# A fused decoder layer: where the maxima and the turned maxima of cross attention stand in the order of work, and which row transfers they wait for

**Profile.** The page is one execution under the profiler, slowest core; times in us unless marked ns, Lnnn a source line. Parts: engine busy times, 40 slices in busy tenths (PEclk is TensorE's granted clock), DMA queues, the critical chain, the costliest instruction groups (busy, mean ns, idle before and its releaser), DMA issues. The chain is left out here.

```text
span 1430.6 us, 24375 instructions
## 1 busy us (share of the span) xinstructions
PE 1179.7 (82%) x9267; PEld 565.7 (40%) x9267; DVE 1003.6 (70%) x2028; ACT 738.9 (52%) x1533; POOL 515.9 (36%) x289
## 2 busy tenths in 40 slices
PE   5768898899999866789899999989998999684444
PEld 3522223343223354344444444444444443462232
DVE  6679988788876275577675766757685762386978
ACT  3136777677777754124444435444444455247762
POOL 8000000000000061035766676666767689310004
PEclk9869999999999996899999999999999999897976
DMA  3710003030000060530403213130404005200001
GB/s 107 162 51 2 1 1 49 2 46 4 1 1 2 2 223 30 161 71 14 116 24 83 45 60 80 60 80 14 126 14 116 24 1 230 60 1 0 0 1 59
DMA packets 34490, 76.06 MB, mean 53 GB/s; under 512 B 5241, under 2 KB 17951, under 8 KB 33990
## 3 DMA queue, kind: packets, MB, share of 16 engines
q1 hardware_dynamic: 34182, 74.23, 18.8%
q0 software_dynamic: 192, 0.27, 0.2%
HBM read 47.10 MB, written 27.37 MB: 52 GB/s over the span
## 5 line engine op out<-in xcount | busy, mean ns | idle before, releaser
L1262 POOL TENSOR_TENSOR total<-total,xprobs 128x1410 f32<-128x1410 f32 (+12 forms) x160 | 399.9, 2500 | 233.9 <-ACT xprobs L1323 229.0
L1323 ACT ACTIVATE xprobs<-psum 128x193 f32<-128x193 f32 (+5 forms) x560 | 224.1, 429 | 326.1 <-PE psum L1497 174.1
L533 DVE TENSOR_REDUCE mx<-psum 128x2 f32<-128x1024 f32 (+3 forms) x320 | 327.9, 1062 | 67.8 <-PE psum L584 36.9
L514 ACT ACTIVATE probs<-psum 128x512 f32<-128x512 f32 (+3 forms) x640 | 295.8, 537 | 146.4 <-PE psum L630 87.1
L1382 DVE CUSTOM_DVE_ANT_0 xjunk<-psum,contraction_rows 128x512 f16<-128x512 f32 (+3 forms) x448 | 239.0, 583 | 70.0 <-PE psum L1447 38.7
L625 PE MATMUL psum<-contraction_rows 64*128 64x512 f16 (+3 forms) x640 | 174.9, 354 | 24.1 <-ACT probs L514 14.0
L1474 PE MATMUL psum<-xprobs,v_st 128*64 128x193 f32 (+5 forms) x1120 | 181.0, 438 | 8.7 <-ACT xprobs L1323 8.2
L1442 PE MATMUL psum<-KHL,QHH 128*128 128x512 f16 (+3 forms) x448 | 146.8, 348 | 30.7 <-DMA middle<-xdense_qk 17.3
L576 PE MATMUL psum<-contraction_rows 64*128 64x512 f16 (+3 forms) x640 | 147.0, 365 | 28.8 <-DVE mx L533 25.8
L1492 PE MATMUL psum<-QHH,KHL 128*128 128x193 f16 (+5 forms) x560 | 164.9, 300 | 3.1 <-ACT xprobs L1323 2.9
L1493 PE MATMUL psum<-contraction_rows,middle 128*128 128x193 f16 (+5 forms) x560 | 163.6, 296 | 0.0
(11 more groups left out here) (200 smaller groups left out, 1580.2 us busy)
## 6 DMA issues: line engine op xcount, KB each, us to landing
xdense_qk<-middle SPq DMA_DIRECT2D x32, 400.2 KB, 4.0
QHH<-xdense_qk SPq DMA_DIRECT2D x16, 400.2 KB, 7.1
KHL<-xdense_qk SPq DMA_DIRECT2D x16, 400.2 KB, 7.1
contraction_rows<-dense_qk SPq DMA_DIRECT2D x48, 128.0 KB
contraction_rows<-att_x SPq DMA_DIRECT2D x5, 800.5 KB, 8.2
contraction_rows<-xdense_qk SPq DMA_DIRECT2D x8, 400.2 KB, 10.1
middle<-xdense_qk SPq DMA_DIRECT2D x8, 400.2 KB, 11.3
att_x<-middle SPq DMA_DIRECT2D x7, 448.0 KB, 3.1
```

Source lines behind the costliest of these rows:

```text
L514: nc.scalar.activation(probs[:, i % SETS, j, q0:], s_ps(n)[:, q0:], ACT.Exp, scale=1.0 / SELF_ONE).then_inc(exp_done, 1)
L533: nc.vector.tensor_reduce(mx[c][:, j:j + 2, t, i], pair(n)[:, :, 0:keys], AX, ALU.max).then_inc(aux_used, 1)
L1262: nc.gpsimd.tensor_tensor(total[0:rows, c, :, q0:n], total[0:rows, c, :, q0:n], probs[0:rows, i % SETS, :, q0:n], ALU.add).then_inc(sum_do ...
L1323: nc.scalar.activation(probs[0:rows, i % SETS, h, lo:hi], s_ps(n)[0:rows, 0:hi - lo], ACT.Exp, scale=1.0 / XONE).then_inc(exp_done, 1)
```

**Old kernel.**

| | before |
|---|---|
| median of 3 runs | 1437.96 us |
| the profiled execution, its own time | 1432.44 us |
| its span in the trace | 1430.6 us |
| mean granted TensorE clock | 0.939 |
| TensorE (PE) busy | 1179.7 us, 82% |
| VectorE (DVE) busy | 1003.6 us, 70% |
| ScalarE (ACT) busy | 738.9 us, 52% |
| GpSimd (POOL) busy | 515.9 us, 36% |

**Computes.**

```python
b, n, _ = x.shape                      # 1, 2048
m = cond.shape[1]                      # 1601
scale = DH ** (-0.5)                   # 16 heads of 64
q = (x @ Wq).reshape(b, n, H, DH).transpose(0, 2, 1, 3)
kv = cond @ Wkv
k, v = jnp.split(kv, 2, axis=-1)
...
dots = jnp.einsum('bhid,bhjd->bhij', q * scale, k)
dots = jnp.where(mask[:, None, None, :], dots, neg)
causal = jnp.triu(jnp.ones((n, m), dtype=bool), k=m - n + 1)
dots = jnp.where(causal[None, None, :, :], neg, dots)
attn = jax.nn.softmax(dots, axis=-1)
out = jnp.einsum('bhij,bhjd->bhid', attn, v)
return out.transpose(0, 2, 1, 3).reshape(b, n, INNER) @ Wo + bo
```

**Modification.** The values of pair 0 take a place in the head between the projections of pair 0 and those of pair 1 (from -1.67, where they began at -1.25). The maxima of chunk 0, for pairs 2 and later, have the places p - 0.79 to p - 0.56 instead of p - 0.82 to p - 0.57. The "shift" item is no longer the last of the spread group: it stands at the group's end, and for pairs 1 and later 0.014 of a turn behind it. The first four row transfers (the high parts in QHH, both parts in KHL) count on a semaphore of their own; the maxima wait for these four alone, and the first score tile of a chunk waits for the other two (QL, KM) as well.

```diff
--- before.py
+++ after.py
@@ -1089,10 +1089,12 @@
     for p in range(XP):
         start = p - 2 if p != 1 else -1.6
         spread([(k, p, n) for k in "qk" for n in range(np_)], start + 0.03, start + 0.9 if p > 1 else start + 0.3)
-        start = p - 1 if p else -1.3
-        spread([("v", p, n) for n in range(nv)], start + 0.05, start + 0.85 if p else start + 0.3)
-        spread(cross_items(p, 0) + [("shift", p, 0)], *((p - 0.82, p - 0.57) if p != 1 else SECOND[0]))
-        spread(cross_items(p, 1) + [("shift", p, 1)], *((p - 0.52, p - 0.04) if p > 1 else SECOND[1] if p else FIRST_LATE))
+        start = p - 1 if p else -1.72
+        spread([("v", p, n) for n in range(nv)], start + 0.05, start + 0.85 if p else start + 0.1)
+        for c, (a, b) in enumerate(((p - 0.79, p - 0.56) if p != 1 else SECOND[0],
+                                    (p - 0.52, p - 0.04) if p > 1 else SECOND[1] if p else FIRST_LATE)):
+            spread(cross_items(p, c), a, b)
+            items.append((turn * (b + (0.014 if p else 0.0)), ("shift", p, c)))
         for c, end in ((0, p + first), (1, p + 1)):
             sums = [("sum", p, c, i) for i in range(len(pieces(XQS[c][1])))]
             spread(sums, end + 0.09, end + 0.18)
@@ -1153,7 +1155,7 @@
         shift_out = sem("shift_out")
         shift_in = sem("shift_in")
         dense_out = sem("dense_out")
-        rows_in = sem("rows_in")
+        high_rows_in, rows_in = sem("high_rows_in"), sem("rows_in")
         inverse_guess = sem("inverse_guess")
         ln_done = sem("ln_done")
         newton = sem("newton")
@@ -1179,11 +1181,13 @@
                     if p >= 2:
                         sp.wait_ge(s_ready, tiles_until[sets_until(p - 2, 1) - 1])
                     if p:
-                        sp.wait_ge(rows_in, 96 * p)
-                    for tile, half, part in ((m.QHH, 0, 0), (m.KHL, 0, 2), (m.KHL, 1, 3), (m.QHH, 1, 0),
-                                             (m.QL, 0, 1), (m.KM, 0, 2)):
+                        sp.wait_ge(high_rows_in, 64 * p)
+                        sp.wait_ge(rows_in, 32 * p)
+                    for tile, half, part, arrived in ((m.QHH, 0, 0, high_rows_in), (m.KHL, 0, 2, high_rows_in),
+                                                      (m.KHL, 1, 3, high_rows_in), (m.QHH, 1, 0, high_rows_in),
+                                                      (m.QL, 0, 1, rows_in), (m.KM, 0, 2, rows_in)):
                         sp.dma_start(tile[XD * half:XD * half + XD, p % 2, :, 0:SX],
-                                     d.xdense[p % 2, part].rearrange("(h d) q -> d h q", h=2)).then_inc(rows_in, 16)
+                                     d.xdense[p % 2, part].rearrange("(h d) q -> d h q", h=2)).then_inc(arrived, 16)
 
                 def shift_row(p, c):
                     q0, n = XQS[c]
@@ -1437,7 +1441,7 @@
                     elif it[0] == "max":
                         _, _, c, t, h, k0, keys, i = it
                         if (c, t, h, i) == (0, 0, 0, 0):
-                            pe.wait_ge(rows_in, 96 * (p + 1))
+                            pe.wait_ge(high_rows_in, 64 * (p + 1))
                         rows = key_rows(t)
                         last = nc.tensor.matmul(bank[0:rows, 0:keys], m.QHH[:, side, h, P * t:P * t + rows],
                                                 m.KHL[:, side, h, k0:k0 + keys], start=True, stop=True)
@@ -1486,6 +1490,7 @@
                     keys, cols = slice(P * kt, P * kt + rows), slice(qa + lo, qa + hi)
                     out = s_ps(n)[0:rows, 0:hi - lo]
                     if kt == 0:
+                        pe.wait_ge(rows_in, 32 * (p + 1))
                         pe.wait_ge(shift_in, 16 * (2 * p + c + 1))
                     if n >= SRING:
                         pe.wait_ge(exp_done, n - SRING + 1)
```

**After the run.** Change in run time: -0.67%.

| | before | after |
|---|---|---|
| median | 1437.63 us (4 runs, 1435.97 to 1440.01) | 1427.09 us (4 runs, 1425.70 to 1428.49) |
| ratio, 95% interval | | 0.9933 (0.9916 to 0.9950) |
| the profiled execution | 1432.44 us | 1427.35 us |
| its span | 1430.6 us | 1425.5 us |
| mean granted TensorE clock | 0.939 | 0.938 |

What follows compares the result with a forecast made beforehand. Cross attention was taken as bound by TensorE, busy 65.27 of 71 us in one pair's stretch. Idle time of 12, 6 and 3 us sums to 21; less a quarter, about 16 us, giving 1422 us, between 1411 and 1435.

Steps and rivals of the forecast that it cites:

- Rows, 12 us: First maxima of six pairs: waiting for four of six transfers and starting later takes 12 of 14.6 us of waiting.
- The quarter taken off for such waits: Cross attention: a quarter off the 21 us sum, for crowded items, VectorE's three-bank ring and waits reappearing, leaving about 16 us.
- The other half of the step: First maxima starting 0.03 of a turn (about 2 us) later help take 12 us off the wait for rows.
- The feared delay of the transfers: Transfer queue: the later shift delays the next pair's row transfers by over a microsecond, so not all the row wait goes.
- Transposes, 6 us: Transposes waiting 7.4 us for VectorE's reduction of the maxima: 0.014 of a turn, about 1 us, later saves 6 us.
- Head, 3 us: Head: pair 0's values fill pair 1's 4.75 us projection stop; with four of six rows, maxima start perhaps 3 us earlier.
- The other side: Every pair's maxima: held-back transfers and crowding cost 1.5 us a pair over the saving, about 1448 us; slower, chance 0.06.

**Why the prediction was right, and where it was wrong.**

The change was forecast at 1422 us, 1411 to 1435, and took 1427.1. The direction and the range held. The terms of the sum, 12 us for the rows, 6 for the transposes and 3 for the head, did not hold one by one.

**The main cause.** The kernel is faster because the maxima of the next pair no longer wait for the fifth and sixth row transfer. With that alone, all places as before, it took 1426.6 us against 1437.7, all of the gain. With every place of the change but the wait for all six, it took 1453.3 against 1437.2. Taken together, the later places add nothing to the separate wait (1427.1 against 1426.6) and cost 16 us without it.

**Rows, 12 us.** The step was that the wait for rows goes and the kernel shortens by it. The wait did go, from 14.6 to 2.6 us. But over five pairs it had been 9.6 us, and with the separate wait alone only 3.7 us of time came of it (3.0 in the full change). Before, TensorE stood idle for rows during part of an addition of GpSimd. With the rows there it fills the three banks of its ring and waits for VectorE, which is held at a small subtraction until that addition ends (796.39 and 796.18 us in one pair): 1.17 us a pair in place of 1.94, with the separate wait alone, and 7.6 us over the five pairs of the full change, from 1.9. The mechanism was right and the term too large. The quarter taken off for such waits was meant for this and was too little. The last part of the stage gave 3.7 us, where the wait for rows was 4.93 us and is 2.64.

The other half of the step, that starting 0.03 of a turn (about 2 us) later takes part of the wait, failed. With chunk 1's transposes late in both kernels, the later place brings the first maxima 0.8 us later behind the issue of the sixth transfer (8.57 against 7.74 us), but chunk 1's late transposes, whose wait stood ahead of them, had brought them earlier by more (from 9.64 to 7.74 us, both with the separate wait alone otherwise); before the change it was 9.77 us. So with all six transfers to wait for, the wait for rows grew from 9.6 to 15.1 us over the five pairs. The feared delay of the transfers by over a microsecond was 0.25 us: in the same pair the sixth is issued 16.76 us after the write-out, from 16.51.

**Transposes, 6 us.** The step "another 0.014 of a turn covers nearly each" failed. It holds for chunk 1, whose wait of 1.06 us a pair is gone. It missed that the order at chunk 0 changes too. The last maxima of chunk 0 now stand behind the first sum of the pair in work, and VectorE has to finish that sum's inverse first. So the next pair's values wait 1.00 us or more a pair for it and the transpose up to another 1.00, where there was no wait before. Over the five pairs: 5.3 us gone at chunk 1, 4.4 at the transposes and 5.6 at the values come. With chunk 0 left as it was, and only chunk 1's transpose late beside the separate wait, the kernel took 1413.3 us, 13 us less than with the separate wait alone. So chunk 1's transpose was worth twice the term, and chunk 0's places took all of it back: two kernels that differ in them alone took 1413.3 and 1427.8 us. The other way round, the change with both transposes back in their places took 1450.7 us, since the wait of 1.06 us at chunk 1 is back and at chunk 0 TensorE stands still for 2.83 us behind the sum and runs on at a granted clock of 0.63.

**Head, 3 us.** The step was that the values of pair 0 fill a stop of 4.75 us and that with four of six rows the first maxima start perhaps 3 us earlier. The stop became 1.88, and the first maxima started 3.3 us earlier after the write-out is issued (18.48 against 21.80 us). Most of it is again the four-of-six wait: with the values back in their old place it is 18.87. At pair 2's projections 1.1 us of it is left, where the separate wait alone had brought 4.1 us to there. The forecast's size was about right for the first maxima, but not for what reaches the end.

**Luck in the total.** The forecast was 16 us and the gain 10.5. That it came within the range rests on a gain of some 13 us at chunk 1 and a loss of as much at chunk 0, and the prediction had neither of this size.

**The other side.** The strongest way to a slower kernel was given as crowded maxima and held-back transfers, 1448 us. It did not come: the transfers were held back by 0.25 us. But a slower kernel was nearer than its chance of 0.06 says: take away the late transposes or the separate wait, and the kernel takes 1450.7 or 1453.3 us.

**What stays open.** The traces show 7.8 us in the stage, the times 10.5. Executions of before took 1432.4 to 1443.8 us, and the longer ones mostly had a lower mean granted clock (0.925 at 1443.8, 0.941 at 1434.1), where the changed kernel kept within 1425.7 to 1428.5. That in the longer ones a row wait is followed by a lower clock, as it was when all six were waited for, would explain it; both traces of before are of short executions, so it isn't shown. Of the 13 us of chunk 1's late transpose the traces show 10.6 in the stage. Its vanished wait and the smaller waits at the maxima and exponentials cover 9.1 of the 11.3 us over the five pairs, and the head is 3.0 us longer in that kernel; why is not shown.

**What to carry to other kernels.**

Before counting a wait as gain, look at what the other engines do during it: a wait that covers another one gives back only the difference. Two waits in one chain don't add up either: taking the first away brings the engine to the second earlier. When items go through one queue in one order, moving an item changes what it stands behind on every engine; write out the new order around each engine's longest item, here the sum with its round trip to ScalarE, before moving anything by a hundredth of a turn. Waiting for the transfers that an instruction reads, and not for the whole set, needs no new place.

**What the runs showed of the hardware.**

- A VectorE instruction can be held for as long as a GpSimd one runs. The subtraction of 193 columns, whose line's shortest instruction took 0.353 us, took 2.97 us when issued 0.14 us after a GpSimd addition of 2.90 us, and the scaling of 12 columns took 1.11 instead of 0.17 us; both ended within 0.21 us of the GpSimd instruction's end. By the Trainium skill, page "SBUF — State Buffer", section "Who interferes with whom", VectorE and GpSimd share one pair of ports: a tensor_tensor with both inputs in SBUF contends with a GpSimd instruction that reads SBUF, a tensor_scalar in a two-port mode contends with GpSimd, and the one that was issued second is blocked until the first is done. The ends of the instructions here agree with that; that the scaling ran in a two-port mode is not shown by them.
- A short stop of TensorE can cost more than itself. After idle times of 3.02 and 2.83 us the mean granted clock of the next 3.6 and 4.4 us was 0.62 and 0.63, a mixture of the two levels of 1.2 and 2.4 GHz; 24 matmuls of 128 columns behind the stop of 2.83 us took 2.38 us instead of 1.51. After 2.71 and 2.92 us elsewhere, and after every row wait of up to 2.38 us in the trace before, it stayed at 1.00. So the length of the stop alone does not tell what it costs. The Trainium skill, page "TensorE: Matmul & The Clock Gate", section "What's actually happening", has the clock set to one of two levels by how busy the engine has been; that it fell right behind the stops agrees.
- The fourth of the six row transfers landed by 788.1 us in the kernel at 1413.3 us, 8.9 us after the sixth was issued; the sixth has a median of about 11.6 us from issue to landing in the trace of the changed kernel. The gap of some 2.7 us (11.6 - 8.9) is an estimate of what the separate wait can take off a wait for rows in one of the five pairs.
